# Graph attention: the mask's units transposed by DMA out of SBUF, stored transposed, and reloaded by segment

## The chip, the core and the metric

The kernel runs on one core of a Trainium2 chip. The metric is the device time of one execution in microseconds. SP (SyncE) is the queue that issues nearly all DMAs here; they all run on the core's 16 DMA engines. DVE is VectorE, ACT is ScalarE, POOL is GpSimd, PE is TensorE.

## What is computed

One graph attention layer with 8 heads of 64 features, a residual and a layer norm, over 6144 nodes with 512 features:

```python
h = jnp.einsum('ni,hif->hnf', x, W)
s1 = jnp.einsum('hnf,hf->hn', h, a1)
s2 = jnp.einsum('hnf,hf->hn', h, a2)
scores = jax.nn.leaky_relu(s1[:, :, None] + s2[:, None, :], negative_slope=0.2)
scores = jnp.where(adj[None] > 0, scores, -9e15)
att = jax.nn.softmax(scores, axis=-1)
out = jnp.transpose(jnp.einsum('hnm,hmf->hnf', att, h), (1, 0, 2)).reshape(N, 512)
x = layernorm(x + jax.nn.elu(out))
```

`adj` is 6144 x 6144 in int32, 151 MB, some 0.5% of it nonzero, with ones on the diagonal.

## The kernel before

**The method.** exp(leaky_relu(s1 + s2)) is a product of a factor of the row and a factor of the column, with one pair of factors where s1 + s2 is positive and another where it is not. So for each head the kernel needs two masks: edges whose score is positive and edges whose score is not. Each mask, in fp8 with ones, is the stationary operand of matmuls against V, which holds h times the column's factor and that factor itself, in fp16 as a high and a low part. The row's factors and the division come afterwards.

**Tiling.** The 6144 rows of the output are cut into 6 blocks of 1024 (NB = 6, IB = 1024). For a block, `adjt` holds the mask transposed: partitions are columns of adj (neighbours), and 48 tiles of 128 neighbours lie one after the other, 1024 bytes each, 48 KB a partition. There is one `adjt`, used by all 8 heads of a block. So the work is 48 pairs of block and head (n = 8b + h), each of 6 segments (s) of 8 tiles. For each segment ACT and DVE make a comparison of s1 and s2 (`compare`, L535 and L804), DVE makes the positive mask by an AND with `adjt` (`take_positive`, L815) and the negative one by an XOR (`take_negative`, L823), and TensorE runs 128 matmuls with 128 x 130 columns for them (L1140). DVE can be at most two segments ahead of TensorE. V is double-buffered and loaded from `v_scratch` for each head, in three parts of 1 MB (`load_v`, L414).

**How adj gets into `adjt`.** A unit is 1024 rows by 256 columns of adj, 1 MB in int32; there are 24 units to a block and 144 in all. For each unit SP issues three DMAs. `load_unit` (L359) brings it to one of two buffers `adj_in`. DVE casts it to bytes, 0x38 where there is an edge, into one of two buffers `adj_f8` (`cast_unit`, L717). `store_unit` (L370) writes the 256 KB to `adj_scratch` in HBM, in rows of 256 bytes. `turn_unit` (L376) reads them back with a transposing DMA on 16-bit elements, so that two neighbouring columns stay together as a pair, into `adjt`. In the trace the buffer of `adj_f8` is called adj_f.

**The order on SP.** SP's program is written out by hand and strictly in order: an instruction that waits holds all behind it.

- Prologue, first part: the 48 tiles of x are loaded (`load_x`, L366), and after every fourth from the 21st on comes a `step(k)`: load of unit k + 2, store of unit k, turn of unit k - 1. TensorE transposes x and multiplies for the scores (L1066, L1076). Eight units are done here.
- Prologue, second part, the h phase: h is computed with fp32 matmuls (L1116), 48 tiles of 8 instructions each; ACT and DVE turn each into V (L580, L585, L780, L793) in stage buffers; SP stores a pair of tiles after every second (L421) and runs a `step` after every third: units 8 to 23.
- Heads: for n and every even s, that is three times in a head, SP issues `load_v`, then a slot for a unit of the next block: `load_unit` two units ahead (it waits for a cast that DVE makes in segment s + 1), then `store_unit`. Beside that go `load_s1` (L464), `store_elu` (L439), and the rows of the layer norm of earlier blocks: `load_rows` (L447, L448), three segments ahead of DVE's `take_rows` (L898), and `store_rows` (L452). `load_v` at s = 0 waits until TensorE has finished the head before.
- Borders: at the last head of a block, after DVE has used segment s of `adjt` for the last time, `reload(b + 1, s)` issues the four turns of that segment; the last segment's four come in the first head of the next block, at s = 0. So 24 turns stand at each of the five borders. `take_positive` waits for them in the first head of a block.

```python
for n in range(NHEADS):                        # SP, cut
    for s in range(NSEG):
        ...
        if b < NB - 1 and s % 2 == 0 and UPH * n + s // 2 + 2 < (NB - 1) * UNITS:
            load_unit(UNITS + UPH * n + s // 2 + 2)
        if b < NB - 1 and s % 2 == 0:
            store_unit(UNITS + UPH * n + s // 2)
        if h == NH - 1 and b < NB - 1 and s < NSEG - 1:
            reload(b + 1, s)
        if h == 0 and b > 0 and s == 0:
            reload(b, NSEG - 1)
```

Of the kernel before, what the change touches and what calls it, by code (L numbers as in the profile page):

```python
# [5 lines left out]
P = 128  # L6
F32, F16, F8 = mybir.dt.float32, mybir.dt.float16, mybir.dt.float8e4
I32, I8, U8, U16 = mybir.dt.int32, mybir.dt.int8, mybir.dt.uint8, mybir.dt.uint16
# [13 lines left out]
IBT = 8  # L22
# [19 lines left out]
def bass_gat(nc, x, adj, W, a1, a2, out):  # L42
# [4 lines left out]
    IB = IBT * P  # L47
    NB = N // IB
# [4 lines left out]
    UNITS = NT // 2  # L53
    UPH = UNITS // NH
# [3 lines left out]
    v_d = nc.dram_tensor("v_scratch", [NH, P, NT, 2 * REG], F16, kind="Internal").ap()  # L58
    a8_d = nc.dram_tensor("adj8_scratch", [NB * UNITS, IB, 2 * P], U8, kind="Internal").ap()
    s1_d = nc.dram_tensor("negs1_scratch", [NH * NT, P], F32, kind="Internal").ap()  # L60
# [5 lines left out]
    with ctx:  # L66
# [3 lines left out]
        def sem(name):  # L70
            return ctx.enter_context(nc.semaphore(name))
# [6 lines left out]
        RB = SEG * IB  # L78
        adjt = sb("adjt", [P, ADJB], U8)
# [16 lines left out]


        adjt16 = adjt[:, :].bitcast(U16)

# [20 lines left out]
        adj_f8 = sb("adj_f8", [P, 2, IBT, 2 * P], U8)  # L120
        z = sb("z", [P, 19072], U8)

        def zf(at, n):
            return z[:, at:at + 4 * n].bitcast(F32)
# [27 lines left out]
        u, t1, t2, t3 = (a.rearrange("p (h t) -> p h t", h=NH) for a in (u_, t1_, t2_, t3_))  # L152

        s1b = [s1b0[:, :], zf(0, IB)]
        raw = zf(8192, 18 * D1).rearrange("p (r f) -> p r f", f=D1)
# [77 lines left out]
        adj_loaded = [sem("adj_loaded0"), sem("adj_loaded1")]  # L233
        adj_cast = sem("adj_cast")
        adj_stored = [sem("adj_stored0"), sem("adj_stored1")]
        adjt_loaded = [sem(f"adjt_loaded{s}") for s in range(NSEG)]
# [70 lines left out]
        x_pairs = x.rearrange("(q p e) f -> q e p f", p=P, e=2)  # L307
        a8_rows = a8_d.rearrange("u (t p) j -> u p t j", p=P)
        out_r = out.rearrange("(t p) f -> t p f", p=P)
# [11 lines left out]
        def general(eng, path):  # L321
            eng.wait_ge(flag_set, 1)
            with eng.If(eng.value_load(flag[0:1, 0:1], min_val=0, max_val=1) != 0):
                path()


# [27 lines left out]
        def _(sp):  # L354
# [12 lines left out]

            def store_unit(g):
                sp.wait_ge(adj_cast, g + 1)
                sp.dma_start(a8_rows[g], adj_f8[:, g % 2]).then_inc(adj_stored[g % 2], 16)  # L370

            def turn_unit(g):
                b, k = g // UNITS, g % UNITS
                for e in range(2):
                    sp.wait_ge(adj_stored[e], (g + 2 - e) // 2 * 16)
                sp.dma_start_transpose(adjt16[:, k * IB:(k + 1) * IB], a8_d[g].bitcast(U16)  # L376
                                       ).then_inc(adjt_loaded[k // 4], 16)

            def step(k):
                load_unit(k + 2)  # L380
                store_unit(k)
                if k == 7:
                    sp.wait_ge(wn_ready, 1)
                if k == 11:
                    sp.wait_ge(x_normed, NT)
                if k == UNITS // 2 + 1:
                    sp.wait_ge(sc_ready, 4)
                if k == O_TOP // (2 * IB) + 1:
                    for e in range(2):
                        sp.wait_ge(v_stored[e], MOVED // 4 * 16)  # L390
                    sp.wait_ge(lo_made, 2 * MOVED)
                if k:
                    turn_unit(k - 1)

# [22 lines left out]
            for t in range(NT):  # L417
# [8 lines left out]
                if t % (2 * SEG) == 2 * SEG - 1:  # L426
                    for e in range(2):
                        sp.wait_ge(v_stored[e], (t + 1) // 4 * 16)
                    load_v(0, t // (2 * SEG))
            turn_unit(UNITS - 1)  # L430

# [22 lines left out]
            def reload(b, s):  # L454
                sp.wait_ge(neg_done, ((b - 1) * NH + NH - 1) * NSEG + s + 1)
                for g in range(b * UNITS + 4 * s, b * UNITS + 4 * s + 4):
                    turn_unit(g)

# [9 lines left out]
            for n in range(NHEADS):  # L468
                b, h = n // NH, n % NH
                for s in range(NSEG):  # L470
# [13 lines left out]
                    if b < NB - 1 and s % 2 == 0 and UPH * n + s // 2 + 2 < (NB - 1) * UNITS:  # L484
                        load_unit(UNITS + UPH * n + s // 2 + 2)
                    if b < NB - 1 and s % 2 == 0:
                        store_unit(UNITS + UPH * n + s // 2)
                    if h == NH - 1 and b < NB - 1 and s < NSEG - 1:
# [197 lines left out]
        def _(dve):  # L686
# [26 lines left out]
            def cast_unit(g):  # L713
                dve.wait_ge(adj_loaded[g % 2], (g // 2 + 1) * 16)
                if g >= 2:
                    dve.wait_ge(adj_stored[g % 2], g // 2 * 16)
                dve.tensor_scalar(adj_f8[:, g % 2], adj_in[:, g % 2], 0.0, float(ONE_F8), ALU.is_gt, ALU.mult  # L717
                                  ).then_inc(adj_cast, 1)
# [90 lines left out]
            def take_positive(n, s):  # L809
                b, h, q = n // NH, n % NH, n * NSEG + s  # L810
                dve.wait_ge(cmp_act, q + 1)
                dve.wait_ge(cmp_dve, q + 1)
                if h == 0:
                    dve.wait_ge(adjt_loaded[s], (b + 1) * 64)
                dve.tensor_tensor(cmp32[q % 4], cmp32[q % 4], adjt32[:, s * SW:(s + 1) * SW], ALU.bitwise_and  # L815
                                  ).then_inc(pos_done, 1)
# [455 lines left out]
```

## Time and profile before

| | |
|---|---|
| time, median of 3 runs | 2485.12 us (2482.55 to 2494.04) |
| the profiled execution | 2483.23 us, its span 2481.4 us |
| TensorE busy | 2372.0 us, 96% of the span |
| VectorE, ScalarE busy | 2224.9 us and 2211.5 us, 90% and 89% |
| granted TensorE clock, mean | 0.986 of full speed |
| the SP queue's packets | 68.1% of the 16 engines' span |
| HBM | 366.74 MB read, 86.77 MB written |

The profile is of one execution. A busy TensorE is one that has a matmul under way. A wait of an engine is put down to what ended it. SP's instructions are DMA issues: their duration is the time that SP was held by one, not the time of the transfer; from the issue to the landing of the last byte is told apart. The DMA share is the busy share of 16 engines by their packets' times, which overlap a little, so that it can pass 1.

### The profile page before, as it was taken

The numbers are of one execution on the slowest core, as the hardware profiler recorded it, in microseconds if no ns is written. First come the engines' busy times: TensorE is split into PE (matmuls) and PEld (weight loads), VectorE is DVE, ScalarE is ACT, GpSimd is POOL, SyncE is SP. The second block draws the span as 40 slices with busy tenths as digits, with TensorE's granted clock in tenths as the row PEclk, the third lists the DMA queues.
The fourth block names the chain that finished last, engine by engine and source line by source line (L and its number), as shares of the span: only waits on it lengthen the run. The fifth ranks groups of instructions, "written<-read, shape, count | busy, mean of one in ns | idle before, by whom it ended". The sixth has DMA issues, their size and how long they took to land.

```text
span 2481.4 us, 83612 instructions
## 1 busy us (share of the span) xinstructions
PE 2372.0 (96%) x37640; PEld 2223.0 (90%) x37640; DVE 2224.9 (90%) x2086; ACT 2211.5 (89%) x2600; POOL 716.7 (29%) x688
## 2 busy tenths in 40 slices
PE   6899889999999999989999899999899999999996
PEld 3343489999999999989999899999899999999996
DVE  6376889999989999899999899999799999899996
ACT  3276889999989999989999889999799999999995
POOL 0000000000005243253342452534334435354550
PEclk9999999999999999999999999999999999999998
DMA  9789995565985656976668966568966668823221
GB/s 268 200 226 283 279 285 169 177 209 156 216 256 177 226 190 200 230 239 216 198 193 208 256 213 210 171 215 204 250 215 203 195 213 193 237 75 131 105 79 40
DMA packets 577128, 496.70 MB, mean 200 GB/s; under 512 B 356336, under 2 KB 528368, under 8 KB 558320
## 3 DMA queue, kind: packets, MB, share of 16 engines
q1 hardware_dynamic: 572320, 489.75, 68.1%
q8 instruction: 296, 4.85, 0.8%
q10 hardware_dynamic: 4448, 1.57, 0.3%
q14 instruction: 64, 0.52, 0.1%
HBM read 366.74 MB, written 86.77 MB: 183 GB/s over the span
## 4 chain that ended last, share of the span: by engine, by line
PE 48%; ACT 3%; DVE 3%; DMA 2%; issue 1%; SPq 1%; POOL 1%; DVEq 0%; ACTq 0%; POOLq 0%
PE ps L1140 48%; ACT shared L535 3%; DMA adj_scratch<-adj_f 1%; SPq L376 1%; DVE shared L815 1%; DVE shared L823 0%; DMA shared<-elu_scratch 0%; POOL lscale L1238 0%; DVE shared L804 0%; DVE z L856 0%; ACT adj_in L630 0%; POOL lshift L1242 0%; DVE adj_f L717 0%; POOL lt L1226 0%; DVE lstats L900 0%
## 5 line engine op out<-in xcount | busy, mean ns | idle before, releaser
L1140 PE MATMUL ps<-shared 128*128 128x130 f16 x36864 | 2111.0, 220 | 48.7 <-DVE shared L823 31.7
L1140 PEld LDWEIGHTS ps<-shared 128*128 128x128 fp8e4 x36864 | 2108.2, 98 | 52.0 <-issue 35.0
L535 ACT ACTIVATE shared<-z,n 128x1024 int8<-128x1024 f32 x912 | 960.7, 1145 | 0.0
L535 ACT ACTIVATE shared<-s1b,n 128x1024 int8<-128x1024 f32 x899 | 947.3, 1145 | 9.4 <-DMA v_scratch<-shared 9.4
L815 DVE TENSOR_TENSOR shared<-shared,adjt 128x2048 int32<-128x2048 int32 x288 | 659.2, 2289 | 76.9 <-ACT shared L535 64.7
L823 DVE TENSOR_TENSOR shared<-shared,adjt 128x2048 int32<-128x2048 int32 x288 | 658.2, 2285 | 4.2 <-PE ps L1140 3.8
L1226 POOL TENSOR_SCALAR lt<-lmv 128x1 f32<-128x1 f32 x40 | 107.7, 2691 | 1525.0 <-DVE lmv L904 1525.0
L717 DVE TENSOR_SCALAR adj_f<-adj_in 128x2048 uint8<-128x2048 int32 x144 | 175.8, 1221 | 31.3 <-DMA adj_scratch<-adj_f 31.3
L1116 PE MATMUL ps<-shared 128*128 128x512 f32 x384 | 170.5, 601 | 13.2 <-ACT shared L580 5.7
L804 DVE TENSOR_SCALAR shared<-s1b,sc 128x1024 int8<-128x1024 f32 x253 | 180.7, 750 | 0.0
L804 DVE TENSOR_SCALAR shared<-z,sc 128x1024 int8<-128x1024 f32 x240 | 171.6, 751 | 0.0
L1116 PEld LDWEIGHTS ps<-shared 128*128 128x128 f32 x384 | 72.2, 191 | 110.0 <-issue 84.8
L610 ACT ACTIVATE z<-ps 128x585 f32<-128x585 f32 x96 | 63.3, 660 | 106.2 <-PE ps L1140 106.2
L1232 POOL TENSOR_TENSOR lt<-lscale 128x1 f32<-128x1 f32 x120 | 128.7, 1072 | 9.6
L1238 POOL TENSOR_TENSOR lscale<-lscale,lt 128x1 f32<-128x1 f32 x120 | 119.2, 994 | 10.0
L1234 POOL TENSOR_TENSOR lt<-lt 128x1 f32<-128x1 f32 x120 | 119.2, 993 | 9.4
L1236 POOL TENSOR_SCALAR lt<-lt 128x1 f32<-128x1 f32 x120 | 99.5, 829 | 10.5
L856 DVE TENSOR_TENSOR z<-ps,z 128x585 f32<-128x585 f32 x96 | 73.1, 761 | 9.6 <-ACT z L610 9.2
L898 DVE TENSOR_TENSOR shared<-shared 128x512 f32<-128x512 f32 x40 | 27.5, 687 | 38.8 <-DMA shared<-elu_scratch 38.8
L866 DVE TENSOR_TENSOR z<-z,ac 128x1040 f32<-128x1040 f32 (+1 forms) x49 | 59.5, 1215 | 0.1
L1229 POOL TENSOR_SCALAR lscale<-lt 128x1 int32<-128x1 int32 x40 | 57.1, 1428 | 3.2
L1066 PE MATMUL ps<-id,z 128*128 128x128 f32 x192 | 31.5, 305 | 25.7 <-DMA z<-in_x_dram 17.9
(108 smaller groups left out, 819.8 us busy)
## 6 DMA issues: line engine op xcount, KB each, us to landing
shared<-v_scratch SPq DMA_DIRECT2D x144, 1040.0 KB, 7.6
adj_in<-in_adj_dram SPq DMA_DIRECT2D x144, 1024.0 KB, 8.0
adj_scratch<-adj_f SPq DMA_DIRECT2D x144, 256.0 KB, 8.5
v_scratch<-z SPq DMA_DIRECT2D x12, 1040.0 KB, 6.3
z<-in_x_dram SPq DMA_DIRECT2D x48, 256.0 KB, 4.3
s1b<-negs_scratch SPq DMA_DIRECT2D x24, 512.0 KB, 6.5
z<-negs_scratch SPq DMA_DIRECT2D x24, 512.0 KB, 6.6
elu_scratch<-z SPq DMA_DIRECT2D x40, 256.0 KB, 4.7
```

The costliest lines, as they stand in the source:

```text
L535: return act.activation(cmp_i8[(n * NSEG + s) % 4][:, c // 2, c % 2], s1b[n % 2], ACT.Sign, bias=n2[:, h, s * SEG + c:s * SEG + c + 1])
L717: dve.tensor_scalar(adj_f8[:, g % 2], adj_in[:, g % 2], 0.0, float(ONE_F8), ALU.is_gt, ALU.mult).then_inc(adj_cast, 1)
L804: i = dve.tensor_scalar(cmp_i8[q % 4][:, c // 2, c % 2], s1b[n % 2], sc[:, NH + h, s * SEG + c:s * SEG + c + 1], -1.0, ALU.is_lt, ALU.mult)
L815: dve.tensor_tensor(cmp32[q % 4], cmp32[q % 4], adjt32[:, s * SW:(s + 1) * SW], ALU.bitwise_and).then_inc(pos_done, 1)
L823: dve.tensor_tensor(neg32[s % 2], cmp32[q % 4], adjt32[:, s * SW:(s + 1) * SW], ALU.bitwise_xor).then_inc(neg_done, 1)
L1116: i = pe.matmul(ps[:, 2 + t % 4], xT[:, t, c], Wsb[:, c], start=(c == 0), stop=(c == KC - 1))
L1140: return pe.matmul(ps[:, r // PER_BANK, at:at + REG], m[:, c // 2, c % 2, t * P:(t + 1) * P], V[hp][:, s * SEG + c, sg], start=first, stop ...
L1226: pool.tensor_scalar(v, lmv[:, 1:2], EPS, None, ALU.add).then_inc(ln_step, 1)
L1232: pool.tensor_tensor(rr, r, r, ALU.mult).then_inc(ln_step, 1)
L1234: pool.tensor_tensor(rr, rr, half, ALU.mult).then_inc(ln_step, 1)
L1236: pool.tensor_scalar(rr, rr, 1.5, None, ALU.add).then_inc(ln_step, 1)
L1238: pool.tensor_tensor(r, r, rr, ALU.mult).then_inc(ln_step, 1)
```

## The change

The transposing DMA reads `adj_f8` in SBUF directly. In the prologue it writes to `adjt`, and nothing is stored in HBM. For the later blocks it writes to one of two buffers `adj_st` in a part of `z` that is free then; SP stores that buffer, already transposed, in `adjt_d` in HBM one slot later, with 2048 bytes to a partition; at a border one plain DMA for each segment loads four units into `adjt`. In `step(k)` the turn is of unit k, so the four conditions move by one. `cast_unit` waits for the turn that has read the buffer, and `take_positive` in block 0 for turns, in later blocks for the segment's load.

```diff
-    a8_d = nc.dram_tensor("adj8_scratch", [NB * UNITS, IB, 2 * P], U8, kind="Internal").ap()
+    adjt_d = nc.dram_tensor("adjt_scratch", [(NB - 1) * UNITS, P, 2 * IB], U8, kind="Internal").ap()
...
+        adj_st = [z[:, 4096 + 2048 * k:6144 + 2048 * k] for k in range(2)]
...
-            def store_unit(g):
+            def turn_unit(g):
                 sp.wait_ge(adj_cast, g + 1)
-                sp.dma_start(a8_rows[g], adj_f8[:, g % 2]).then_inc(adj_stored[g % 2], 16)
-
-            def turn_unit(g):
-                b, k = g // UNITS, g % UNITS
-                for e in range(2):
-                    sp.wait_ge(adj_stored[e], (g + 2 - e) // 2 * 16)
-                sp.dma_start_transpose(adjt16[:, k * IB:(k + 1) * IB], a8_d[g].bitcast(U16)
-                                       ).then_inc(adjt_loaded[k // 4], 16)
+                m = g - UNITS
+                if m >= 2:
+                    sp.wait_ge(adj_stored[m % 2], m // 2 * 16)
+                to = adjt[:, g * 2 * IB:(g + 1) * 2 * IB] if m < 0 else adj_st[m % 2]
+                sp.dma_start_transpose(to.bitcast(U16).rearrange("p (t i) -> p t i", t=IBT), adj_f8[:, g % 2].rearrange("p t j -> p (t j)").bitcast(U16)
+                                       ).then_inc(adj_turned[g % 2], 16)
+
+            def store_unit(m):
+                g = UNITS + m
+                sp.wait_ge(adj_turned[g % 2], (g // 2 + 1) * 16)
+                sp.dma_start(adjt_d[m], adj_st[m % 2]).then_inc(adj_stored[m % 2], 16)
 
             def step(k):
                 load_unit(k + 2)
-                store_unit(k)
-                if k == 7:
+                if k == 6:
                     sp.wait_ge(wn_ready, 1)
-                if k == 11:
+                if k == 10:
                     sp.wait_ge(x_normed, NT)
-                if k == UNITS // 2 + 1:
+                if k == UNITS // 2:
                     sp.wait_ge(sc_ready, 4)
-                if k == O_TOP // (2 * IB) + 1:
+                if k == O_TOP // (2 * IB):
                     for e in range(2):
                         sp.wait_ge(v_stored[e], MOVED // 4 * 16)
                     sp.wait_ge(lo_made, 2 * MOVED)
-                if k:
-                    turn_unit(k - 1)
+                turn_unit(k)
...
-            turn_unit(UNITS - 1)
...
             def reload(b, s):
                 sp.wait_ge(neg_done, ((b - 1) * NH + NH - 1) * NSEG + s + 1)
-                for g in range(b * UNITS + 4 * s, b * UNITS + 4 * s + 4):
-                    turn_unit(g)
+                m = (b - 1) * UNITS + 4 * s
+                for e in range(2):
+                    sp.wait_ge(adj_stored[e], (m + 4) // 2 * 16)
+                sp.dma_start(adjt[:, s * RB:(s + 1) * RB].rearrange("p (u i) -> p u i", u=4),
+                             adjt_d[m:m + 4].rearrange("u p i -> p u i")).then_inc(adjt_loaded[s], 16)
...
-                    if b < NB - 1 and s % 2 == 0:
-                        store_unit(UNITS + UPH * n + s // 2)
+                    if s % 2 == 0 and 0 < UPH * n + s // 2 <= (NB - 1) * UNITS:
+                        store_unit(UPH * n + s // 2 - 1)
+                    if s % 2 == 0 and b < NB - 1:
+                        turn_unit(UNITS + UPH * n + s // 2)
...
             def cast_unit(g):
                 dve.wait_ge(adj_loaded[g % 2], (g // 2 + 1) * 16)
                 if g >= 2:
-                    dve.wait_ge(adj_stored[g % 2], g // 2 * 16)
+                    dve.wait_ge(adj_turned[g % 2], g // 2 * 16)
...
-                if h == 0:
-                    dve.wait_ge(adjt_loaded[s], (b + 1) * 64)
+                if h == 0 and b == 0:
+                    for e in range(2):
+                        dve.wait_ge(adj_turned[e], (4 * s + 4) // 2 * 16)
+                elif h == 0:
+                    dve.wait_ge(adjt_loaded[s], b * 16)
```

## Rows read from the trace of the kernel before

**Rows 1.** Two stretches of heads: us, busy of each engine, PEclk, DMA share, GB/s.

```profile
420.00:660.00 240.00, 240.00 (x4221) 240.00 (x4219) 227.85 (x183) 231.45 (x232) 0.00 (x0) 1.00 0.63 186
...
1100.00:1400.00 300.00, 300.00 (x5274) 300.00 (x5272) 293.83 (x247) 292.41 (x295) 124.94 (x119) 1.00 0.71 201
```

**Rows 2.** TensorE's waits, 345 to 2380 us: us in total, times, longest.

```profile
PE ps L1140 <- DVE shared L823: 31.7, 7, 9.1
PE ps L1140 <- DVE z L856: 10.0, 7, 2.8
```

**Rows 3.** VectorE's waits for DMAs, 420 to 2380 us: total, times, longest.

```profile
DVE shared L898 <- DMA shared<-elu_scratch: 38.8, 4, 12.1
DVE shared L815 <- DMA adjt<-adj_scratch: 8.9, 1, 8.9
```

**Rows 4.** SP's and VectorE's timelines at the second border: start, us held or busy.

```profile
1025.10 11.04 SPq L376 DMA_TRANSPOSE adjt<-adj_scratch  x4
...
1042.69 11.13 SPq L376 DMA_TRANSPOSE adjt<-adj_scratch  x4
1053.92 0.52 SPq L447 DMA_DIRECT2D shared<-in_x_dram  x1
1054.49 0.42 SPq L448 DMA_DIRECT2D shared<-elu_scratch  x1
...
1057.76 0.69 DVE L898 TENSOR_TENSOR shared<-shared 128x512 f32<-128x512 f32 x1 [10.41 <-DMA shared<-elu_scratch]
```

**Rows 5.** SP's timeline while x comes in: start, us held.

```profile
39.68 0.42 SPq L359 DMA_DIRECT2D adj_in<-in_adj_dram  x1
...
70.42 5.77 SPq L376 DMA_TRANSPOSE adjt<-adj_scratch  x1
76.30 1.94 SPq L366 DMA_DIRECT2D z<-in_x_dram  x4
...
96.60 0.42 SPq L359 DMA_DIRECT2D adj_in<-in_adj_dram  x1
```

**Rows 6.** TensorE's waits, 0 to 420 us: total, times, longest.

```profile
PE ps L1066 <- DMA z<-in_x_dram: 17.9, 8, 5.9
```

**Rows 7.** Three stretches of the h phase, columns as in rows 1.

```profile
150.00:200.00 50.00, 50.00 (x118) 21.95 (x117) 34.60 (x60) 37.95 (x138) 0.00 (x0) 1.00 1.02 284
200.00:250.00 50.00, 42.46 (x97) 17.61 (x96) 32.62 (x56) 34.59 (x122) 0.00 (x0) 1.00 1.08 291
250.00:300.00 50.00, 45.81 (x99) 18.92 (x100) 43.78 (x69) 40.06 (x127) 0.00 (x0) 0.97 1.05 280
```

**Rows 8.** The matmuls of h: duration ns min/median/max, first and last start.

```profile
L1116 PE MATMUL ps<-shared x384: 592/592/1057, 117.8 to 301.7; 128*128 128x512 f32 x192
```

**Rows 9.** ScalarE's waits for stage buffers, 0 to 420 us: total, times, longest.

```profile
ACT z L585 <- DMA v_scratch<-z: 15.9, 7, 4.3
...
ACT adjt L585 <- DMA v_scratch<-adjt: 9.3, 4, 2.6
...
ACT shared L585 <- DMA v_scratch<-shared: 5.8, 3, 2.4
```

**Rows 10.** Two turns back to back, in the chain that ended last: start, us.

```profile
1033.54 1.25 SPq L376
1034.88 1.26 SPq L376
```

**Rows 11.** All turns: time SP was held, ns min/median/max, first and last start.

```profile
L376 SPq DMA_TRANSPOSE adjt<-adj_scratch x144: 1159/1258/8506, 41.8 to 2131.9; - x144
```

**Rows 12.** SP's timeline in a head away from a border: start, us held.

```profile
1122.10 5.52 SPq L447 DMA_DIRECT2D shared<-in_x_dram  x1
```

**Rows 13.** SP's longest waits over the run: total, times, longest.

```profile
SPq L359 <- DVE adj_f L717: 585.8, 82, 11.9
SPq L414 <- PE ps L1140: 472.4, 42, 30.9
```

**Rows 14.** Issues of the stores: count, KB each, median us to landing.

```profile
adj_scratch<-adj_f SPq DMA_DIRECT2D x144, 256.0 KB, 8.5
```

More of the change, by code:

```diff
@@ L95, in bass_gat @@
         adjt32 = adjt[:, :].bitcast(I32)
-        adjt16 = adjt[:, :].bitcast(U16)
         def pairs(area):
@@ L234, in bass_gat @@
         adj_cast = sem("adj_cast")
+        adj_turned = [sem("adj_turned0"), sem("adj_turned1")]
         adj_stored = [sem("adj_stored0"), sem("adj_stored1")]
@@ L307, in bass_gat @@
         x_pairs = x.rearrange("(q p e) f -> q e p f", p=P, e=2)
-        a8_rows = a8_d.rearrange("u (t p) j -> u p t j", p=P)
         out_r = out.rearrange("(t p) f -> t p f", p=P)
```

## The prediction

> **What bounds the kernel now.** I read busy time by stretch, then who waited for whom, and last SP's timeline where a wait pointed. In two long stretches of heads, 540 us together, TensorE is busy without a gap, at full clock, while the 16 DMA engines are busy for 0.63 and 0.71 [rows 1]: nothing that only makes a transfer there cheaper shows in the time. 5274 matmuls in 300 us are 56.9 ns each, so a head of 768 takes 43.7 us and one of its six segments 7.3 us. The change can win in two places only.
>
> One is the borders, where the next block of adj must be in adjt. Between 345 and 2380 us TensorE waited 31.7 us for L823 (take_negative), in seven pieces, and 10.0 us for L856 [rows 2]. VectorE was late there because it waited itself: once 8.9 us for a turned unit, four times, 38.8 us together, for the rows of the layer norm [rows 3]. SP's timeline shows why those rows were late. At the second border SP spends 11.04 us on four turns, 11.13 us on the next four, and only then issues the row loads, at 1053.92 and 1054.49; VectorE has stood idle for 10.41 us [rows 4]. SP is held in the turns, so this is a queue late by its own work.
>
> The other is the prologue. With x coming in, SP goes round six times from 39.68 to 96.60 us, 9.5 us each: four x tiles, a 1 MB unit, a store and a turn that holds SP for 5 to 6 us [rows 5]; TensorE waits 17.9 us for x [rows 6]. In the h phase the DMA engines are busy beyond 1.0 on this measure. TensorE's fp32 matmuls run without a gap at 118 in 50 us up to 200 us, and at 97 and 99 in the next two stretches [rows 7]; the last starts at 301.7 [rows 8]. The 40 missing matmuls, at 50/118 = 0.424 us, are 17 us. ScalarE waits there for stage buffers to be stored: 15.9 + 9.3 + 5.8 = 31 us [rows 9].
>
> **The change, part by part.** *Stores.* The 144 stores in 256-byte pieces become 120 in whole 2048-byte rows; 24 go altogether, all in the prologue. What one costs the queue has no row of its own. The nearest is a turn, which moves the same bytes in pieces of the same size: turns back to back start 1.34 us apart [rows 10]. So removing a store is worth between nothing, where another engine holds the stage, and 1.34 us: 8 x 1.34 = 10.7 us in the x phase, 16 x 1.34 = 21.4 us in the h phase. The x phase is bound by the queue (TensorE's 17.9 us for x is more than 10.7); I take **9 us**, as some x issues wait on other things. The h phase is capped by the 17 us of TensorE's gaps; I take **15 us**.
>
> *Turns.* 144 stay, but their source is now SBUF, and no row shows one of these. Below: 1.16 us of SP's time, the shortest [rows 11]. Above: 5 to 6 us, what one held SP in the prologue [rows 5]. I take 1.34 us of the queue, as same bytes, same pieces and same destination lie nearest to [rows 10], with SP held as before, until what was queued ahead has drained. The rows show a turn at 262,144 B in 1.34 us, 196 GB/s. The Trainium skill (Advanced Engine Details and Errata, X-Bar Transpose (TRN2)) expects 350 to 400 GB/s. By it a turn would be some 0.7 us, an estimate, and 24 turns would free about 15 us more of the queue, which the same two ceilings cap; the sum goes by the row.
>
> *Order and waits.* A prologue step no longer turns the unit before but its own, and the tail turn goes. That turn waits for a cast for which load_unit(k + 2) just ahead of it has already waited, so SP stands no longer. In the heads each slot of two segments issues load, store of the unit before, turn. Behind the turn on SP stand the row loads, store_elu and the next load_v. The hold there is not new in kind: with a full queue a plain row load holds SP for 5.52 us today [rows 12]. SP waits 585.8 us for casts and 472.4 us for TensorE over the run [rows 13], 7.3 us for each of 144 slots, so 5 to 6 us of hold has cover; without it the row loads would be late in every head. Cast g waits for turn g - 2, issued two slots ahead (29 us); turn m waits for store m - 2, one slot ahead (14.6 us); both are covered by landings of some 8 us [rows 14]. In the x phase cast and turn are two steps of 9.5 us apart, covered too.
>
> *Borders.* 120 turns leave them; 30 plain loads of 1 MB come, each held under 1 us when the queue is free. The last head of a block now holds SP for three turns (15 to 18 us) spread over 44 us, in place of 20 turns there and four at the start of the next head, at some 11 us for four where the queue is full [rows 4]. The last reload waits for the store of the last unit, issued in the same slot: 10 us, then its own 8 us, so it lands some 15 to 18 us after that slot's cast in segment 1; segment 5 needs it four segments later, 29 us. The row loads come behind it, some 10 us after the cast, and are needed in segment 4, 22 us. Of the 31.7 us I take back **26 us**, about 1 us left at each border; bounds 0 and 33 (with a little of L856's 10.0).
>
> **Sum.** 9 + 15 + 26 = 50 us off the profiled execution's 2483.23 gives 2433; the median shown lies 1.9 us above that execution, so 2435.
>
> **The rivals.** *A. A turn out of SBUF costs the queue as much as turn and store before.* For: its source rows are partitions, of which no row shows a price. Against: the stores read SBUF in the same pieces, and nothing marks them as slow. Then the prologue gains nothing and the borders 26: 2485 - 26 = 2459.
>
> *B. The turn is dear, and the kernel slower.* The place is the saturated prologue, where each microsecond beyond 2 x 1.34 = 2.7 adds to 24 steps. It decides from 2.7 + 26/24 = 3.8 us a turn, where it eats what the borders give. At 5.8 us, the hold of [rows 5] taken as transfer time, the prologue grows by 24 x 3.1 = 74: 2485 + 74 - 26 = 2533. For: the hold is that long. Against: the hold ends before its data moves, and unblocked turns follow at 1.34 us. The Trainium skill (DMA: Bandwidth & Descriptors, the table of sequencer times beside its section on why a DMA increments its semaphore by 16) lists SBUF-to-SBUF transposes of earlier generations at 262,144 cycles for 8,192 tiles, 32 cycles a tile. With the 256-byte tile of the same page's section SDMA does more than copy, and SP's 1.2 GHz (Trainium Kernel Development and Optimization, NeuronCore Architecture), that is an estimate of 27 us a turn, over 600 us for 24; with tiles of 2 KB it is 3.4 us. No run here shows which; 0.03 of the chance of B is for the 27 us.
>
> *C. The borders stay late.* The last reload now hangs on a store just issued; if it holds SP as long as four turns did, the rows are late again. For: SP cannot pass the waiting reload. Against: 18 us of landing against 29. Prologue alone: 2485 - 24 = 2461.
>
> *D. Nothing to measure.* The holds of 120 turns make row loads or stores late by a fraction in many heads and eat the gain: 2485.
>
> **How the numbers follow.** Forecast 0.52 (its own range 2415 to 2450), A 0.14, C 0.10, D 0.09, B 0.15. The bottom of the range is the forecast with its ceilings: 17.9 + 17 + 33 = 68 gives 2417, rounded down to 2415. The top reaches A, C and D, 2486; B is left out, with a tail below 2415. A measurement of this kernel can tell some 0.5%, 12.4 us, from no change. Faster by more: forecast, A and C, 0.76. Within: D, 0.09. Slower: B, 0.15.
>
> **What would show it.** The first matmul of L1140 some 24 us earlier; SP's round with x near 8.3 us; TensorE's waits for L823 down to about 5 us; VectorE's waits for the row loads and for adjt gone; SP's turns spread over the heads. The forecast is wrong if turns follow more slowly than 1.34 us when nothing is ahead of them, if the prologue keeps its length, or if VectorE waits for a turned unit or for rows inside the heads.

## The result and the profile after

The changed kernel takes **2411.82 us** (median, 2411.34 to 2413.68). The kernel before, measured beside it, takes 2486.1 us (2482.55 to 2494.04). The ratio is 0.9698 (0.9674 to 0.9722): 74 us less. Forecast were 50 us less, 2435 us, and the time lies 3 us under the range's lower end.

The profiled execution of the changed kernel took 2411.99 us, its span 2410.2 us against 2481.4 us, so 71.2 us are to be found. The starts of a few matmuls cut the span into parts. The matmul of h, L1116 before, is L1124 now; that of the heads, L1140, is L1148. The heads' matmuls before, by line; columns: count, duration in ns as minimum/median/maximum, first and last start in us.

```profile
L1140 PE MATMUL ps<-shared x36864: 217/220/315, 302.2 to 2461.6; 128*128 128x130 f16 x200
```

The matmuls of h and of the heads after:

```profile
L1124 PE MATMUL ps<-shared x384: 592/592/1061, 104.6 to 278.4; 128*128 128x512 f32 x192
...
L1148 PE MATMUL ps<-shared x36864: 217/220/315, 278.9 to 2390.3; 128*128 128x130 f16 x200
```

| part | before, us | after, us | difference | forecast |
|---|---|---|---|---|
| up to the first matmul of h (x phase) | 117.8 [rows 8] | 104.6 | -13.2 | -9 |
| h, first matmul to first matmul of the heads | 184.4 | 174.3 | -10.1 | -15 |
| heads, first to last matmul | 2159.4 | 2111.4 | -48.0 | -26 |
| behind the last matmul of the heads | 19.8 | 19.9 | 0.1 | 0 |

So the prologue comes out as its sum said (23.3 us against 24), though neither of its parts does, and the heads give nearly twice the forecast.

**The heads.** TensorE's waits between 345 and 2380 us, after; columns as in [rows 2]:

```profile
PE ps L1148 <- DVE z L864: 1.6, 2, 1.3
PE ps L1148 <- issue: 0.4, 1, 0.4
```

41.7 us have become 2.0. But 4.3 us of the 41.7, namely 1.5 of L823 and 2.8 of L856, lie between 345 and 420 us, at the start of block 0 and not at a border. The changed kernel has them still; its heads begin 23 us earlier, so that they now stand ahead of 345 us. Its waits between 0 and 420 us show them:

```profile
PE ps L1148 <- DVE z L864: 2.8, 1, 2.8
...
PE ps L1148 <- DVE shared L831: 1.6, 1, 1.6
```

VectorE's waits between 420 and 2310 us, after; in [rows 3] the row loads and a turned unit stood here:

```profile
DVE shared L823 <- ACT shared L540: 52.5, 105, 1.6
DVE shared L831 <- PE ps L1148: 0.9, 1, 0.9
```

No DMA is left among them. The page's table of the costliest groups has the heads' matmuls as a whole, before and after; columns: count, busy us, mean ns, idle time before them and what ended most of it:

```profile
L1140 PE MATMUL ps<-shared 128*128 128x130 f16 x36864 | 2111.0, 220 | 48.7 <-DVE shared L823 31.7
```

```profile
L1148 PE MATMUL ps<-shared 128*128 128x130 f16 x36864 | 2100.9, 220 | 10.7 <-DVE z L864 4.4
```

The idle time falls by 38.0 us, which explains only part of the 48.0. The rest is in the busy time: the same 36,864 matmuls are busy for 10.1 us less. After the gaps at the borders the clock was lower. The kernel before at its fourth and fifth border, the matmuls of L1140 alone; columns: stretch, its length, TensorE's busy time and matmuls, the same for weight loads, granted clock, DMA share, GB/s:

```profile
1786.00:1791.00 5.00, 0.40 (x5) 0.43 (x6) 0.50 1.10 374
1791.00:1800.00 9.00, 9.00 (x121) 9.00 (x120) 0.74 0.68 210
2143.00:2148.00 5.00, 3.10 (x55) 3.13 (x55) 1.00 0.32 98
2148.00:2155.00 7.00, 5.17 (x91) 5.03 (x89) 1.00 0.47 133
```

In the fourth border's gap TensorE is busy for 0.40 of 5 us and the granted clock is 0.50, the level of 1.2 GHz. In the 9 us behind it TensorE is busy throughout, but the clock is 0.74 on the mean and 121 matmuls are done where 9.00 / 0.0569 = 158 fit at the level of 2.4 GHz. The missing 37 are 2.1 us. At the fifth border, with two gaps of 2.1 and 1.8 us, the clock stays at 1.00. Counted in this way over 20 to 45 us at each border, the first four lose 1.6 to 3.3 us each and the fifth 0.2 us: some 9 of the 10.1 us.

**SP.** Its timeline after, in the x phase: one round's load, turn and four x tiles, and the load six rounds on; start, us held. L374 is the turn.

```profile
41.05 0.42 SPq L359 DMA_DIRECT2D adj_in<-in_adj_dram  x1
41.53 4.44 SPq L374 DMA_TRANSPOSE adjt<-adj_f  x1
46.07 1.98 SPq L366 DMA_DIRECT2D z<-in_x_dram  x4
...
82.13 0.42 SPq L359 DMA_DIRECT2D adj_in<-in_adj_dram  x1
```

The same timeline at the second border; L380 is the store, L459 the reload:

```profile
990.65 2.81 SPq L380 DMA_DIRECT2D adjt_scratch<-z  x1
993.56 4.40 SPq L374 DMA_TRANSPOSE z<-adj_f  x1
1001.15 0.38 SPq L459 DMA_DIRECT2D adjt<-adjt_scratch  x1
1001.63 0.90 SPq L447 DMA_DIRECT2D shared<-in_x_dram  x1
1002.58 0.42 SPq L448 DMA_DIRECT2D shared<-elu_scratch  x1
```

Six rounds with x take 41.08 us, 6.85 us each, where they took 9.5 [rows 5]. At the border the last reload goes out 10.5 us behind the store on which it waits, is held for 0.38 us, and the row loads follow it at once; before, two bunches of 11 us of turns stood there [rows 4].

**The prologue.** TensorE's costliest groups up to 118 us, before; columns: count, busy us, mean ns, idle time before and what ended it.

```profile
L1076 PE MATMUL ps<-shared,Wa 128*16 128x512 f32 x96 | 47.7, 644 | 2.2 <-DVE Wa L709 2.2
L1066 PE MATMUL ps<-id,z 128*128 128x128 f32 x192 | 31.5, 305 | 25.7 <-DMA z<-in_x_dram 17.9 <-ACT shared L554 7.7
```

The same two groups after, in the same stretch:

```profile
L1084 PE MATMUL ps<-shared,Wa 128*16 128x512 f32 x96 | 45.0, 613 | 2.6 <-DVE Wa L714 2.6
L1074 PE MATMUL ps<-id,z 128*128 128x128 f32 x192 | 29.9, 301 | 16.3 <-DMA z<-in_x_dram 8.3 <-ACT shared L559 7.8
```

The waits for x fall by 9.6 us, about the 9 forecast, and the busy time of the two lines by 4.3 us with them. Stretches of the changed kernel, two in the heads and one in the h phase; columns as in [rows 1]:

```profile
420.00:660.00 240.00, 240.00 (x4220) 240.00 (x4218) 227.74 (x184) 230.88 (x232) 0.00 (x0) 1.00 0.79 229
1100.00:1400.00 300.00, 299.63 (x5265) 299.51 (x5263) 293.51 (x246) 292.33 (x295) 122.77 (x119) 1.00 0.82 239
...
200.00:250.00 50.00, 48.79 (x111) 20.59 (x111) 42.85 (x71) 41.13 (x137) 0.00 (x0) 1.00 1.03 285
```

The DMA share of the heads rises from 0.63 and 0.71 [rows 1] to 0.79 and 0.82, and nothing there takes longer: TensorE waits 0.4 us in 540. In the h phase 111 matmuls stand where 97 stood [rows 7].

### The profile page after: what moved, and what is told of

Same layout as the page of the kernel before. It is cut to its first block, busy times and chain, and to the rows that moved or that the text cites. A ratio compares the mean times of both kernels' runs of the same rounds, so it can differ in the third digit from the quotient of the medians.

```text
span 2410.2 us, 83632 instructions
## 1 busy us (share of the span) xinstructions
PE 2356.2 (98%) x37640; PEld 2214.3 (92%) x37640; DVE 2225.2 (92%) x2086; ACT 2209.5 (92%) x2600; POOL 692.7 (29%) x688
## 4 chain that ended last, share of the span: by engine, by line
PE 82%; ACT 5%; DMA 3%; DVE 2%; SPq 1%; issue 1%; ACTq 0%; DVEq 0%
PE ps L1148 82%; ACT shared L540 4%; DMA v_scratch<-shared 1%; DMA v_scratch<-adjt 1%; SPq L374 1%; DMA v_scratch<-z 1%; DMA adjt<-adj_f 0%; DVE shared L823 0%; DVE shared L798 0%; ACT adjt L585 0%; DVE adjt L798 0%; SPq L359 0%; ACT shared L585 0%; DVE z L798 0%; DVE shared L809 0%
## 5 line engine op out<-in xcount | busy, mean ns | idle before, releaser
L1148 PE MATMUL ps<-shared 128*128 128x130 f16 x36864 | 2100.9, 220 | 10.7 <-DVE z L864 4.4
L1148 PEld LDWEIGHTS ps<-shared 128*128 128x128 fp8e4 x36864 | 2099.7, 97 | 12.5 <-DVE shared L823 7.8
L823 DVE TENSOR_TENSOR shared<-shared,adjt 128x2048 int32<-128x2048 int32 x288 | 659.4, 2290 | 69.7 <-ACT shared L540 66.3
L1124 PE MATMUL ps<-shared 128*128 128x512 f32 x384 | 169.0, 600 | 4.7 <-ACT z L585 2.3
L1124 PEld LDWEIGHTS ps<-shared 128*128 128x128 f32 x384 | 72.7, 191 | 99.4 <-issue 86.7
L1240 POOL TENSOR_TENSOR lt<-lscale 128x1 f32<-128x1 f32 x120 | 119.9, 999 | 9.6
L1244 POOL TENSOR_SCALAR lt<-lt 128x1 f32<-128x1 f32 x120 | 101.9, 849 | 10.5
L585 ACT ACTIVATE z<-ps,z 128x64 f32<-128x64 f32 x192 | 41.7, 326 | 10.8 <-DVE z L785 10.8
L1084 PE MATMUL ps<-shared,Wa 128*16 128x512 f32 x96 | 45.0, 613 | 2.6 <-DVE Wa L714 2.6
```

The lines of the kernel that those rows point to most:

```text
L1124: i = pe.matmul(ps[:, 2 + t % 4], xT[:, t, c], Wsb[:, c], start=(c == 0), stop=(c == KC - 1))
L1148: return pe.matmul(ps[:, r // PER_BANK, at:at + REG], m[:, c // 2, c % 2, t * P:(t + 1) * P], V[hp][:, s * SEG + c, sg], start=first, stop ...
L1240: pool.tensor_tensor(rr, r, r, ALU.mult).then_inc(ln_step, 1)
L1244: pool.tensor_scalar(rr, rr, 1.5, None, ALU.add).then_inc(ln_step, 1)
```

## The experiments

Twelve runs, each compared with the kernel before on its own chip. "The changed kernel" is the one above; differences to its 2411.82 us go across chips, where the medians of a changed version lie up to 2 us apart and those of the kernel before up to 4.

**1 and 2. The two halves alone.** The first kernel takes only the prologue from the change: block 0 is turned out of SBUF and not stored, the other blocks go through the borders as before. The second takes only the later blocks; block 0 is stored in pieces and turned from HBM as before.

```diff
 # 1, from the kernel before
             def step(k):
                 load_unit(k + 2)
-                store_unit(k)
...
-                if k:
-                    turn_unit(k - 1)
+                turn_here(k)
```

```diff
 # 2, from the changed kernel
             def step(k):
                 load_unit(k + 2)
+                store_rows_of(k)
...
-                turn_unit(k)
+                if k:
+                    turn_first(k - 1)
```

> The change made in block 0 alone: units of the prologue are turned out of SBUF and not stored, blocks 1 to 5 as before. If the two parts add up (my theory now): the first matmul of L1140's kind starts near 279 us as in the changed kernel (302 before), TensorE's waits in the heads stay near 41 us, and the time is 2486 - 23 = 2463 us. If the prologue's gain is only lateness moved on (rival): the first heads give it back, and the time stays above 2475 us.

> The change made in the heads alone: the prologue stores in rows and turns out of HBM as before, blocks 1 to 5 are turned out of SBUF, stored turned and loaded by segment. If the two parts add up: first matmul of the heads near 302 us, TensorE's waits in the heads from 41 to about 2 us, and with them the slower clock behind each gap, so 2486 - 48 = 2438 us. If the borders are worth the 26 us of my prediction, and the rest of the 48 us seen in the heads came with the shorter prologue (rival): 2460 us.

The prologue alone: 2454.37 us (2443.37 to 2457.91), ratio 0.9858 (0.9828 to 0.9889), 32 us less and 9 under the 2463 expected. Its first matmul of the heads starts at 274.9 us. The waits of VectorE for DMAs stay, as its waits between 420 and 2310 us show:

```profile
DVE shared L907 <- DMA shared<-elu_scratch: 45.2, 4, 14.0
...
DVE shared L824 <- DMA adjt<-adj_scratch: 7.1, 1, 7.1
```

The borders alone: 2441.36 us (2437.43 to 2443.45), ratio 0.981 (0.9788 to 0.9833), 45 us less. The first matmul of the heads starts at 305.4 us, as late as before, and TensorE's waits between 345 and 2380 us are gone but for those of block 0's start and one at the end:

```profile
PE ps L1167 <- DVE z L883: 4.4, 3, 2.8
PE ps L1167 <- DVE shared L850: 1.3, 1, 1.3
```

32 + 45 = 77 against 74 measured: the halves add up within the intervals, and each is where the profile puts it.

**3 and 6. What a store costs the full queue.** In the prologue of the changed kernel each unit of block 0 is stored as well, where nobody reads it: once in pieces of 256 bytes, as the kernel before stored it, and once as it lies, with 2048 bytes to a partition.

```diff
             def step(k):
                 load_unit(k + 2)
+                sp.wait_ge(adj_cast, k + 1)
+                sp.dma_start(a8_rows[k], adj_f8[:, k % 2]).then_inc(rows_stored[k % 2], 16)
...
 # 6, in its place
+                sp.dma_start(w_d[k], adj_f8[:, k % 2].rearrange("p t j -> p (t j)")).then_inc(rows_stored[k % 2], 16)
...
```

> The changed kernel, with block 0's units also stored in rows of 256 bytes as before, which nothing reads: it does the removed stores and keeps the new source of the turn. If the stores alone were the prologue's gain: SP's round with x goes from 6.85 back to 9.5 us, the h phase begins near 117 us (104.6 in the changed kernel), and the time is 2412 + 23 = 2435 us. If a store costs the 1.34 us of my prediction and the rest came from the turn's new source: a round of some 8.2 us, the h phase from some 112 to 115 us, 2424 us.

> The changed kernel with the 24 units of block 0 also stored, unturned, in whole rows of 2048 bytes, which nothing reads; beside e3_stores_kept it changes the size of the pieces alone. If the price of a store is its pieces of 256 bytes: SP's round with x stays under 7.8 us (6.85 without a store, 9.5 with one in pieces), and the time is 2412 + 5 to 12 us. If the price is the bytes, or the wait of one transfer behind another (rival): a round of 9 us or more and some 2440 us, as e3_stores_kept.

With pieces 2442.41 us (2440.28 to 2444.4), 30.6 us above the changed kernel and 7 above the higher of the two expectations; with whole rows 2425.38 us (2423.69 to 2427.06), 13.6 above it, a little more than expected. SP's timeline in the x phase with pieces, one round from load to load:

```profile
44.37 0.43 SPq L362 DMA_DIRECT2D adj_in<-in_adj_dram  x1
44.84 0.57 SPq L388 DMA_DIRECT2D adj_scratch<-adj_f  x1
45.46 6.77 SPq L377 DMA_TRANSPOSE adjt<-adj_f  x1
...
54.33 0.42 SPq L362 DMA_DIRECT2D adj_in<-in_adj_dram  x1
```

The same with whole rows:

```profile
40.95 0.42 SPq L361 DMA_DIRECT2D adj_in<-in_adj_dram  x1
41.42 0.57 SPq L387 DMA_DIRECT2D rows_scratch<-adj_f  x1
42.04 3.82 SPq L376 DMA_TRANSPOSE adjt<-adj_f  x1
...
47.98 0.43 SPq L361 DMA_DIRECT2D adj_in<-in_adj_dram  x1
```

The store's issue holds SP for 0.57 us in both; its price appears in the turn behind it, 6.77 us against 3.82. Over the six rounds, from 44.37 to 101.56 and from 40.95 to 85.84 us, a round takes 9.53 and 7.48 us, against 6.85 without a store. So a store in pieces costs the queue 2.7 us and one in whole rows 0.6. The pieces are most of it. The store accounts for all that the prologue gained: with it, the first matmul of the heads is at 306.9 us again (302.2, 304.4 and 305.4 in the three kernels with the old prologue: before, 7 and 2). The round is then also that of the kernel before, 9.5 us, in which the turn read HBM: to a round of this full queue a turn out of SBUF is no cheaper and no dearer than one out of HBM. The Trainium skill (DMA: Bandwidth & Descriptors, Specifications) wants transfers of 512 bytes and more for the full rate, since below that the DMA engines read, modify and write; the two rounds agree in the direction.

**9. What a turn out of SBUF costs.** Each unit of block 0 is turned a second time, 23 more turns, into the place that the next unit fills afterwards.

```diff
+                if k:
+                    sp.wait_ge(spare_turned, k * 16)
                 turn_unit(k)
+                if k + 1 < UNITS:
+                    sp.dma_start_transpose(adjt[:, (k + 1) * 2 * IB:(k + 2) * 2 * IB].bitcast(U16).rearrange("p (t i) -> p t i", t=IBT),
+                                           adj_f8[:, k % 2].rearrange("p t j -> p (t j)").bitcast(U16)
+                                           ).then_inc(spare_turned, 16)
...
```

> The changed kernel with each unit of block 0 turned twice out of SBUF, the second time to the place of the next unit, which overwrites it later; 23 turns more, nothing else. It prices a turn out of SBUF, which no row before showed. If a turn costs the queue the 1.34 us of my prediction: SP's round with x goes from 6.85 to some 8.2 us and the time to about 2412 + 15 to 25 us. If it is as dear as a store in pieces (rival; 2.65 us a round in e3_stores_kept): a round of 9.5 us and some 2440 us or more.

2443.21 us (2440.98 to 2445.38), 31 us above the changed kernel, the first matmul of the heads at 305.1 us. SP's timeline, one round; L399 is the added turn:

```profile
43.13 0.43 SPq L360 DMA_DIRECT2D adj_in<-in_adj_dram  x1
43.64 4.93 SPq L375 DMA_TRANSPOSE adjt<-adj_f  x1
48.63 2.52 SPq L399 DMA_TRANSPOSE adjt<-adj_f  x1
...
53.24 0.42 SPq L360 DMA_DIRECT2D adj_in<-in_adj_dram  x1
```

The six rounds run from 43.13 to 99.92 us, 9.47 us each, 2.6 more than without the second turn. The wait that the edit adds on SP, for the second turn of the unit before, holds it for 0.7 us in all in these rounds, so nearly all of the 2.6 us is the turn's. Behind another turn it holds SP for 2.41 us at the least and 2.83 in the median; two turns out of HBM followed each other in 1.34 us [rows 10]. 1.34 us was too little by half as the price of a turn in a round. Its own transfer is shorter: in the round shown the first turn lands 8.7 us after its issue, at 52.3 us, and the second 4.6 us after its own, at 53.2, so some 0.9 us apart. More of the 2.6 us stands in the four x tiles behind it, each of which lands 1.0 us after the transfer ahead of it in the median, 0.7 in the changed kernel.

**4, 8, 10 and 12. Why a turn holds SP.** The theory: SP is held until what is queued ahead has drained, here the 1 MB load just issued. Then the turn ahead of the load is held for less. In experiment 4 it is put there in the prologue and in the heads, in 10 in the prologue alone; 8 is 4 with one unit more done before h; 12 is 4 once more, beside the changed kernel once more (11).

```diff
             def step(k):
-                load_unit(k + 2)
...
                 turn_unit(k)
+                load_unit(k + 2)
...
 # 8, from 4
-        EARLY = 8
+        EARLY = 9
```

> The changed kernel with the turn issued ahead of the 1 MB unit load in each prologue step and in each slot of the heads. If a turn holds SP until what is queued ahead of it has drained (theory): the median hold of the 24 turns of the prologue falls from 4.45 us to under 3 us, the loads that follow are held instead, stage stores go out sooner, and the time is between 2404 and 2412 us. If the hold is the turn's own work (rival): it stays near 4.4 us, and the time is the same within 3 us.

> The turn issued ahead of the unit load in the prologue alone; the heads as in the changed kernel. If the 4.8 us of e4_turn_first came from the h phase (theory; its fp32 matmuls took 169.6 us there, 173.8 in the changed kernel): 2407 us, within 2 us of e4_turn_first. If they came from the heads (rival): 2412 us, as the changed kernel.

> The kernel with the turn issued first, with nine units in place of eight done before the scores are read back, so that one unit's load and turn fall into the stretch in which the DMA queue stands nearly idle (some 20 us ahead of the h phase). If the h phase is still bound by the queue: it is one unit shorter there, 2407 - 2 to 5 us. If TensorE's own fp32 matmuls bind it by now (rival; 384 x 0.424 = 163 us of some 170): the same time within 2 us.

> The changed kernel, unaltered, on the same chip and beside the same runs of the kernel before as e12_turn_first_again, since the two were so far measured against different runs. If turning first is worth the 4 us that the h phase shows: 4 us above e12_turn_first_again. If that was the spread between chips: within 1.5 us of it.

> The kernel of e4_turn_first, unaltered, beside e11_changed_again: some 4 us below that one if turning first is worth it, with fp32 matmuls of the h phase that take some 170 us against 173 to 174; within 1.5 us of it if the difference was the spread between chips.

Experiment 4 took 2406.98 us (2405.5 to 2408.25). The turns of the changed kernel, by line: time SP was held, ns minimum/median/maximum, first and last start.

```profile
L374 SPq DMA_TRANSPOSE z<-adj_f x120: 1320/2512/9456, 298.8 to 2025.5; - x120
L374 SPq DMA_TRANSPOSE adjt<-adj_f x24: 3477/4454/7694, 34.7 to 290.0; - x24
```

The same in experiment 4:

```profile
L374 SPq DMA_TRANSPOSE z<-adj_f x120: 1232/1514/4946, 293.5 to 2021.9; - x120
L374 SPq DMA_TRANSPOSE adjt<-adj_f x24: 1238/2348/5474, 34.1 to 285.4; - x24
```

The median hold falls from 4.45 to 2.35 us in the prologue and from 2.51 to 1.51 in the heads. So the hold is not the turn's own work; it depends on what stands ahead, as the theory says. But SP is not held until the load ahead has drained: in the round of the changed kernel shown above, the load issued at 41.05 us lands 8.0 us later, at 49.1, and the turn behind it lets SP go at 45.97; in all 24 turns of the prologue SP goes on 2.7 us or more before that load has landed. What ends the hold was not followed. Nor is it peculiar to turns: in experiment 4 the x tiles behind the load are held in the turn's place, as SP's timeline shows (start, us held).

```profile
42.10 4.83 SPq L366 DMA_DIRECT2D z<-in_x_dram  x4
```

The four x tiles took SP 1.98 us behind the turn. The x phase gains nothing by the new order (first matmul of h at 105.0 us against 104.6), since the queue is full either way: a round takes 6.9 us in both. The h phase does, 104.6 to 278.4 against 105.0 to 274.6, and on one chip (11 and 12) 105.3 to 278.2 against 105.2 to 276.0. Single profiles do not settle it, as the changed prologue's h phase took only 170.8 us in experiment 1; the medians below do. Experiment 10 took 2408.21 us (2406.46 to 2408.95), so the prologue's turns give all of it, and those in the heads nothing that can be told. Experiment 8 took 2409.18 us (2407.58 to 2410.21): one unit more before h brings nothing. On one chip the changed kernel took 2412.8 us (2411.46 to 2413.13) and the turn first 2408.76 us (2407.92 to 2409.87), five runs each that do not overlap. So the turn first gives 4 us, 0.17%, on the changed kernel, and is the fastest version here. With medians up to 2 us apart from chip to chip it takes such a pair to see it.

**5. What a gap costs.** The changed kernel with an idle TensorE put back at each border: VectorE's AND for segment 4 of a block's first head is done five times more, which delays VectorE by 5 x 2.29 us.

```diff
+                if h == 0 and b > 0 and s == 4:
+                    for r in range(5):
+                        dve.tensor_tensor(cmp32[q % 4], cmp32[q % 4], adjt32[:, s * SW:(s + 1) * SW],
+                                          ALU.bitwise_and).then_inc(again, 1)
+                        dve.wait_ge(again, (b - 1) * 5 + r + 1)
```

> The changed kernel, with VectorE made late on purpose once behind each of the five borders: in the first head of a block, segment 4, the AND of take_positive is done six times in place of once (five repeats of 2.29 us, 11.4 us, near the 9 to 12 us that VectorE stood idle there before). If a gap of TensorE costs its length and a stretch of slower clock behind it (my theory for the head's 48 us): TensorE's waits come to some 25 to 35 us in all, its busy time on the heads' matmuls rises by 5 to 10 us over 2100.9, and the time by the sum of both, 2412 + 30 to 45 us. If a gap costs its length alone (rival): the busy time stays within 2 us of 2100.9 and the time rises by the waits only.

2462.04 us (2461.1 to 2464.35), 50.2 us above the changed kernel, where 30 to 45 were expected; the span grows by 52.4. TensorE's waits between 345 and 2380 us (the heads' matmul is L1154 there):

```profile
PE ps L1154 <- DVE shared L829: 21.4, 5, 4.4
PE ps L1154 <- DVE z L870: 10.2, 6, 1.9
PE ps L1154 <- DVE shared L837: 5.6, 4, 2.3
```

The heads' matmuls at the first border, a stretch with a gap and the 10 us behind it:

```profile
671.00:676.00 5.00, 1.35 (x13) 1.35 (x14) 0.78 0.00 0
676.00:686.00 10.00, 10.00 (x140) 10.00 (x138) 0.77 0.33 91
```

The page's table has the heads' matmuls here as:

```profile
L1154 PE MATMUL ps<-shared 128*128 128x130 f16 x36864 | 2118.5, 220 | 47.5 <-DVE shared L829 24.9
```

The waits grow from 2.0 to 37.7 us, by 35.7, and the busy time of the same matmuls from 2100.9 to 2118.5, by 17.6 where 5 to 10 were expected; 53.3 together, about the span's 52.4. In the 10 us after the gap TensorE is busy without a pause at a mean clock of 0.77 and does 140 matmuls where 176 fit. The waits come from VectorE's repeated work alone, with no transfer added, and the DMA share is 0.00 in the gap and 0.33 behind it; so the idle TensorE suffices for the slower clock behind it, and a full DMA queue is not needed. Here a microsecond of waits brought half a microsecond more of slow matmuls, in the kernel before a quarter (10.1 on 38.0): the share is no constant.

**7. Were the rows late because of the last bunch alone?** The kernel before, with the last reload (four turns) one segment later, behind the row loads.

```diff
-                    if h == 0 and b > 0 and s == 0:
+                    if h == 0 and b > 0 and s == 1:
                         reload(b, NSEG - 1)
```

> The kernel before with one line moved: the last four turns of a border are issued one segment later, behind the row loads of the layer norm. If the bunch of turns as a whole is what makes SP late (theory): VectorE's wait for the rows falls from 38.8 us to under 12 us, its wait for turned units rises from 8.9 us to over 25 us, TensorE's waits stay above 25 us, and the time stays within 12 us of 2486. If it was only the rows' place behind the turns (rival): both waits of VectorE fall, and the time is 2486 - 30 to 40 us.

2477.33 us (2474.12 to 2481.65), ratio 0.9966 (0.9951 to 0.9982), 8 us less. VectorE's waits for DMAs between 420 and 2310 us:

```profile
DVE shared L815 <- DMA adjt<-adj_scratch: 26.7, 5, 9.0
DVE shared L898 <- DMA shared<-elu_scratch: 14.9, 4, 4.9
```

The wait for rows falls from 38.8 [rows 3] to 14.9 us, somewhat more than the 12 us expected, and the wait for turned units rises from 8.9 to 26.7; TensorE still waits 32.8 us of 41.7. The wait moves to whatever stands behind the turns. The bunch as a whole is late, not the place of its last four.

## Why the prediction was right in direction and too small

**What bounds the kernel** held: two places, the borders and the prologue, and experiments 1 and 2 win in each of them alone. That cheaper transfers inside the heads show nowhere held too: the DMA share there even rose, without a trace in the time, and shorter holds of SP there were worth nothing (4 against 10).

**Borders: the step that failed.** "Of the 31.7 us I take back 26", with 33 as the upper bound; 48.0 came back. The mechanism was right, its price was not, in two ways. Each gap was priced at its length alone: this is the larger miss. The granted clock behind a gap stood in the trace of before and was not read there; 10.1 us of shorter busy time came with the waits, and experiment 5 makes the same out of idle time alone, 17.6 us on 35.7. And of L856's 10.0 us no more than "a little" entered the bound and nothing the sum; 5.9 of them, all but block 0's 2.8 and 1.3 near the end, were the same lateness of VectorE at the borders, met at another line, and went with it. With the 30.2 us of L823 that stand at the borders (the other 1.5 were block 0's), these are 36.1 us of waits; the start of the heads gave 2 more. 38.0 of idle and 10.1 of busy time make the 48.0. The whole overshoot of the range comes from this step: with 48 in place of 26 the sum gives 2483.2 - 72 = 2411.

**x phase: 9 forecast, 13.2 measured.** The waits taken back came near it (9.6 us), and the busy time fell here by 4.3 us as well, at a granted clock that rose from 0.96 to 1.00 between 40 and 120 us. The price of a store was wrong: bounded by 1.34 us from two turns back to back, it is 2.7 (experiment 3). That pace told how soon the next turn was accepted when SP had held back the rest, not what 256 KB in pieces cost a queue with other work in it. So that the waits came near was luck.

**h phase: 15 forecast, 10.1 measured.** It was sized by TensorE's 17 missing us, of which the matmuls of h waited only 13.2; their waits fall to 4.7, and their busy time from 170.5 to 169.0. TensorE still misses 11 us (173.8 against 384 x 0.424 = 163), these 4.7 and 6 of busy time; 2 to 4 of them return when the turn goes out ahead of the load. ScalarE still waits 12.4, 5.5 and 1.9 us for stage stores, 20 us of 31 [rows 9]. What holds the rest was not followed.

**Turns.** Taken at 1.34 us of the queue; one more in a round costs 2.6 (experiment 9), and out of SBUF as much as out of HBM (experiment 3). The turn's price stands in no term of the sum, as each turn was there already; so it is not what made the prologue's total come out near the result. That is luck: the x phase gave 4.2 us more and the h phase 4.9 us less than forecast. The Trainium skill (Advanced Engine Details and Errata, X-Bar Transpose (TRN2)) expects 350 to 400 GB/s. By the landings of experiment 9, 262,144 bytes in some 0.9 us, the turn's own transfer runs at near 300 GB/s, somewhat under it, and the measurement decides; what a round pays for a turn, 2.6 us, is more than this transfer. That SP is held "until what was queued ahead has drained" did not hold for the changed kernel (experiment 4).

**Order and waits** held: no wait for casts, turns or stores appeared among TensorE's; the last reload went out 10.5 us behind its store, 10 forecast; turns in the heads hold SP for 2.5 us in the median, 9.5 at most, where 5 to 6 were taken, and the cover was enough.

**The rivals.** A needed a turn as dear as turn and store together, 9.5 us a round without a store; the round is 6.85. Its "nothing marks them as slow" was wrong of the stores, though: in pieces they cost 2.7 us a round. B needed 3.8 us a turn, and 2.6 were measured; the shortest turn out of SBUF held SP for 1.23 us (experiment 4), which leaves no room for B's 27 or 3.4. C and D needed waits of VectorE for DMAs in the heads; there are none. Of the signs announced, the first matmul of the heads came 23.3 us earlier (24), the waits for L823 went below the 5 us given, VectorE's waits for rows and for `adjt` went, and the turns are spread; the round of 8.3 us was missed.

## What to carry to other kernels

Price a stall of TensorE at more than its length: look at the granted clock in the stretch behind each gap, count the matmuls there against the full pace, and add what is missing, gap by gap, since the share differs; and add up the waits of all lines that the same late engine causes. Price a transfer in a full queue by the length of a round that holds it and one that doesn't, not by the pace of its issue with nothing else to do. Work that comes in bunches on a queue strictly in order delays whatever stands behind it: moving one victim ahead shifts the wait (experiment 7); with the turns spread over the heads, and plain loads in their place at the border, it was gone (experiment 2).

## What the hardware showed that was not expected

- 256 KB stored from SBUF to HBM cost a full queue 2.7 us in pieces of 256 bytes and 0.6 us in rows of 2048.
- Transposing DMAs back to back out of SBUF held SP for 2.41 to 3.90 us each, 2.83 in the median, against 1.25 and 1.26 out of HBM [rows 10], though there at the end of a bunch of four; ahead of the load one out of SBUF held it for 1.23 at the least, and in a round of the full queue the two sources cost the same, 9.53 and 9.5 us.
- The issue of a transposing DMA holds its queue by what stands ahead: 4.45 us in the median behind a 1 MB load, 2.35 ahead of it; behind the load SP goes on 2.7 us or more before that has landed.
- Two turns out of SBUF landed some 0.9 us apart, yet the second lengthened the round by 2.6 us.
- 35.7 us of idle TensorE, in pieces of 4.4 us and less, made 17.6 us of slower matmuls; the kernel before had 38.0 us more of idle time than the changed one and 10.1 us of slower matmuls, and two gaps of 2.1 and 1.8 us at one border left its clock at 1.00.
